# Zero products on TensorE in two mixture-of-experts phases, and a reordered router and base sum in the second of them

## Chip, cores and metric

One Trainium2 chip, all eight cores. Every core runs the same program on its own 512 tokens of 128 channels and exchanges nothing with the others. The metric is the device time in microseconds of the slowest core, the median of the runs; a second figure, the span, is one core's time from its first to its last instruction.

## What is computed

Eight stages, each followed by adding the stage's input and a layer norm over the 128 channels: attention, experts, attention, a feed-forward stage, attention, experts, attention, experts. The diff touches the first experts stage ("phase 0") and the last ("phase 3"):

```
# phase 0: 8 experts of width 352, the best 2 of (softmax + bias), weighted by their softmax
out[t] = sum over chosen e of  silu(c x w1[e]) * (c x w3[e]) @ w2[e],      c = softmax weight
# phase 3: 8 experts of width 512, the best 2, weights renormalised to cw
h     = new_gelu(x @ w1[e].T + b1[e])
out_e = h @ w2[e].T + b2[e]
output = output + cw[:, e:e+1] * out_e
x = layernorm(x + output)
```

## The kernel before, in words

The tokens lie along the 512 columns, channels along the partitions. A product in nearly full float32 precision is made of three f32r matmuls (`product`, lines 738 to 740): high part by high part, and two with a low part. Everything that goes in must thus be split: the high part is made by ScalarE (ACT), the low part by VectorE (DVE) or GpSimd (POOL). The order on each engine is written out by hand; engines meet only at semaphores, and each engine takes its instructions in order.

**Zero products.** `keep_clock_up` (line 70) issues matmuls of a 128x128 by a 128x512 bf16 tile of zeros into a PSUM bank that is free at that point. They compute nothing that is used.

**Phase 0** (`experts0_phase`). The hidden width of all experts is cut into 22 units of 128. `first(k)` makes gate and up of unit k (six matmuls), `second(k)` adds the unit's part of the output into `out_bank` (three matmuls). PE's order: transposes of x (line 953), router, first(0) to first(3), transposes of the coefficients, ten zero products, and a loop over k from 4 to 27 with first(k) while k < 22 and second(k - 6) from k = 6; ahead of these the coefficient rows of an expert (line 944), and at k = 6, before first(6), twelve zero products. first(k) waits until DVE has scaled unit k - 2 (`scaled`, line 1100). second(k) waits until DVE has made the unit's low part (line 1104). After the loop PE waits for the sum (`acc_ready`, DVE line 1141), transposes it (line 987), and issues 18 zero products. DVE takes the norm's statistics from the transposed banks, and the next attention starts when all engines are through (its first PE line is 265).

**Phase 3** (`experts3_phase`). 32 units, four an expert. PE: transposes of x (line 1509), router, then for k from 0 to 35: first(k) (three matmuls into one of four banks) while k < 32, and second(k - 4) from k = 4 (three matmuls into one of two output banks). first(k) and second(k) wait for the low part `lo` of unit k - 4 (DVE line 1658). ACT makes the gelu of unit k (line 1568) and then the high part of unit k - 1 (line 1549); every fourth high part is DVE's (line 1654). The ranking of the router (`Routing.piece`, lines 763 to 808) is cut into six pieces that DVE makes at units 0 to 5, each ahead of the unit's low part. At k = 8 PE transposes the coefficients (line 1526, ahead of second(4)). At k = 9 it makes the base product b2 by coefficients (line 1530) into `c_bank`. DVE adds x to it into `misc` after the low part of unit 9 (line 1662) and so frees `c_bank`. The coefficient rows of expert 0 (line 1505) go into the same bank at k = 10 and wait for that, with two zero products ahead of them, those of expert 1 at k = 11, the others at every fourth k. ACT copies each to SBUF (line 1555). DVE then multiplies an expert's output by its rows (line 1615) and adds it to `misc` (1618, for the last expert into `acc`, 1620). At the end PE waits for `acc` and transposes it (line 1537); norm and store follow.

The waits ahead of the coefficient rows, as they stand:

```
if e == 0:
    pe.wait_ge(pick_ready, 1)
    pe.wait_ge(coefT_parts_ready, 1)
    pe.wait_ge(base_read, 1)
else:
    pe.wait_ge(c_ready, e)
```

Of the kernel before, what the change touches and what calls it, by code (L numbers as in the profile page):

```python
# [69 lines left out]
def keep_clock_up(nc, bank, const, times):  # L70

    for _ in range(times):
        nc.tensor.matmul(bank, const["zeros"][:, 0:P], const["zeros"][:, :], start=True, stop=True)  # L73


def attention_phase(nc, semaphores, name, x_sb, cats, params, const, causal, alibi, pre_norm, residual, prefetch,
# [767 lines left out]
def experts0_phase(nc, semaphores, x_sb, weights, const, small, I):  # L844
# [5 lines left out]
    with ctx:  # L850
# [72 lines left out]
        @block.tensor  # L923
        def _(pe):
            def first(k):

                wait_weights(pe, k)
                if 2 <= k < EARLY + 2:
                    pe.wait_ge(early_read, min(k - 1, EARLY))
                elif k >= EARLY + 2:  # L930
                    pe.wait_ge(scaled, k - 1)
                for bank, at in ((g_bank, GATE), (u_bank, UP)):
                    m = product(nc, bank[k % 2][:, :], w_parts, x_parts, (slice(None), k % WRING, at),
                                (slice(None), slice(None)), True, True)
                m.then_inc(hid_psum, 1)

            def coefficient_rows(n):

                if n >= 2:
                    pe.wait_ge(c_ready, n - 1)  # L940
                if n == KINDS // 2:
                    pe.wait_ge(pick_ready, 2)
                for i, part in enumerate(coefT_parts):
                    m = nc.tensor.matmul(c_bank[n % 2][:, :], pick[:, n, :], part[:, :], start=(i == 0), stop=(i == 1))
                m.then_inc(c_psum, 1)

            def second(k):
                pe.wait_ge(hid_lo, k + 1)
                product(nc, out_bank[:, :], w_parts, hid[k % HRING], (slice(None), k % WRING, DOWN),
                        (slice(None), slice(None)), k == 0, k == UNITS0 - 1).then_inc(hid_used, 1)  # L950

            for t in range(NT):
                m = nc.tensor.transpose(misc[:, t * P:(t + 1) * P], x_sb[:, t, :], ident[:, :])
            m.then_inc(xT_psum, 1)
            keep_clock_up(nc, out_bank[:, :], const, 3)
            pe.wait_ge(*const["small_loaded"])
            pe.wait_ge(xT_ready, 1)
            for t in range(NT):
                m = nc.tensor.matmul(logits[:, t, :], xT[:, t * P:(t + 1) * P], router[:, :], start=True, stop=True)
            m.then_inc(logits_psum, 1)  # L960
            keep_clock_up(nc, out_bank[:, :], const, 2)
            pe.wait_ge(x_parts_ready, 1)
            for k in range(EARLY):
                first(k)

            pe.wait_ge(coef_ready, 1)
            for t in range(NT):
                m = nc.tensor.transpose(misc[0:E8, t * P:(t + 1) * P], coef[:, t, :], ident[:, :])
            m.then_inc(coefT_psum, 1)
            keep_clock_up(nc, out_bank[:, :], const, 10)  # L970
            pe.wait_ge(pick_ready, 1)
            pe.wait_ge(coefT_parts_ready, 1)
            ahead = 0
            for k in range(EARLY, UNITS0 + LAG):
                for _ in range(2):
                    if ahead < KINDS and first_unit[ahead] <= k + 1:
                        coefficient_rows(ahead)
                        ahead += 1
                if k == LAG:
                    keep_clock_up(nc, out_bank[:, :], const, 12)  # L980
                if k < UNITS0:
                    first(k)
                if k >= LAG:
                    second(k - LAG)
            pe.wait_ge(acc_ready, 1)
            for t in range(NT):
                nc.tensor.transpose(y_banks[t][:, 0:D], acc[:, t * P:(t + 1) * P], ident[:, :]).then_inc(y_psum, 1)
            pe.wait_ge(c_ready, KINDS)
            keep_clock_up(nc, c_bank[0][:, :], const, 18)

        @block.scalar
# [391 lines left out]
def experts3_phase(nc, semaphores, x_sb, weights, const, small, I, out, stored):  # L1383
# [4 lines left out]
    with ctx:  # L1388
# [80 lines left out]
        def _(pe):  # L1469
# [24 lines left out]
            def coefficient_rows(e):  # L1494

                if e == 0:
                    pe.wait_ge(pick_ready, 1)
                    pe.wait_ge(coefT_parts_ready, 1)
                    pe.wait_ge(base_read, 1)
                else:  # L1500
                    pe.wait_ge(c_ready, e)
                if e < 2:
                    keep_clock_up(nc, c_bank[:, :], const, 2)
                for n, part in enumerate(coefT_parts):
                    m = nc.tensor.matmul(c_bank[:, :], pick[:, e, :], part[:, :], start=(n == 0), stop=(n == 1))  # L1505
                m.then_inc(c_psum, 1)
# [12 lines left out]
            for k in range(UNITS + HT3):  # L1519
                if k < UNITS:  # L1520
                    first(k)
                if k == 8:

                    pe.wait_ge(coef_ready, 1)
                    for t in range(NT):
                        m = nc.tensor.transpose(misc[0:E8, t * P:(t + 1) * P], coef[:, t, :], ident[:, :])
                    m.then_inc(coefT_psum, 1)
                if k == 9:
                    pe.wait_ge(coefT_ready, 1)
                    nc.tensor.matmul(c_bank[:, :], b2[:, :], coefT[:, :], start=True, stop=True).then_inc(base_psum, 1)  # L1530
                if k >= HT3:
                    second(k - HT3)
                if k >= 10 and (k % HT3 == 2 or k == 11):
                    coefficient_rows(0 if k == 10 else k // HT3 - 1)
            pe.wait_ge(acc_ready, 1)
            for t in range(NT):
                nc.tensor.transpose(hid_bank[t][:, 0:D], acc[:, t * P:(t + 1) * P], ident[:, :]).then_inc(y_psum, 1)
# [2 lines left out]
        def _(act):  # L1540
# [24 lines left out]
            for k in range(UNITS):  # L1565
                e, i = k // HT3, k % HT3
                act.wait_ge(hid_psum, k + 1)
                nc.scalar.activation(hid_bank[k % 4][:, :], hid_bank[k % 4][:, :], ACT.Gelu_apprx_tanh,  # L1568
                                     bias=b1[:, k:k + 1]).then_inc(gelu_done, 1)
                if k >= 1 and hi_on_act(k - 1):  # L1570
                    hi_part(k - 1)
                if k == 1:
                    split_hi(1, 1)
                if k == 4:
                    act.wait_ge(*const["small_loaded"])
                    nc.scalar.activation(pick[:, :, :], small["m3_pick"][:, :].rearrange("e (s c) -> e s c", s=E8),
                                         ACT.Copy).then_inc(pick_ready, 1)
                if k == 8:
                    act.wait_ge(coefT_psum, 1)
                    nc.scalar.activation(coefT[:, :], misc[0:E8, :], ACT.Copy).then_inc(coefT_ready, 1)  # L1580
                if k == 10:
                    rows_of(0)
                if k > 10 and i == 3:
                    rows_of(e - 1)
            rows_of(E8 - 1)
# [21 lines left out]
        def _(dve):  # L1607
            V = nc.vector

            def add_expert(e):  # L1610

                dve.wait_ge(out_psum, e + 1)
                dve.wait_ge(c_ready, e + 1)
                dve.drain()
                V.tensor_tensor(weighted[:, :], out_bank[e % 2][:, :], c_rows[e % 2][:, :], ALU.mult).then_inc(out_read, 1)  # L1615
                dve.drain()
                if e < E8 - 1:
                    V.tensor_tensor(misc[:, :], misc[:, :], weighted[:, :], ALU.add)
                else:
                    V.tensor_tensor(acc[:, :], misc[:, :], weighted[:, :], ALU.add).then_inc(acc_ready, 1)  # L1620
# [9 lines left out]
            dve.wait_ge(*const["small_loaded"])  # L1630
            for k in range(UNITS):
                e, i = k // HT3, k % HT3
                if k < 6:
                    if k == 0:
                        dve.wait_ge(exp_ready, 1)
                    m = routing.piece(dve, k, by_expert(rank), None, coef[:, :, :], True)
                    if k == 5:
                        m.then_inc(coef_ready, 1)
                if k == 8:
                    dve.wait_ge(coefT_ready, 1)  # L1640
                    V.tensor_copy(coefT_parts[0][:, :], coefT[:, :])
                    dve.drain()
# [1 line left out]
                                    ALU.subtract).then_inc(coefT_parts_ready, 1)  # L1644
                if k == 11:
                    add_expert(0)
                if i == 0 and e >= 3:
                    add_expert(e - 2)
                hi, lo = hid[e % 2][i]
# [6 lines left out]
                if e >= 2:  # L1656
                    dve.wait_ge(out_psum, e - 1)
                V.tensor_tensor(lo[:, :], hid_bank[k % 4][:, :], hi[:, :], ALU.subtract).then_inc(lo_ready, 1)  # L1658
                if k == 9:

                    dve.wait_ge(base_psum, 1)
                    V.tensor_tensor(misc[:, :], c_bank[:, :], xT[:, :], ALU.add).then_inc(base_read, 1)
            add_expert(E8 - 2)
            add_expert(E8 - 1)
            rows = [bank[:, 0:D] for bank in hid_bank]
# [550 lines left out]
```

## Time and profile before

| what | us |
| --- | --- |
| median of 3 runs (482.31 to 518.02) | 482.88 |
| the profiled execution | 483.43 |
| span of its slowest core (core 7) | 481.6 |
| span of the fastest cores (1 and 5) | 472.5 |
| PE busy on core 7 | 434.7 |
| DVE, ACT, POOL busy on core 7 | 291.3, 271.0, 163.9 |

The profiled execution's time is 1.8 us more than the span of its slowest core; that part lies ahead of the first instruction and behind the last. All times in the rows are from the start of the span of their core. "Granted clock" is the share of TensorE's full clock (2.4 GHz) that the chip granted in a stretch: 1.00 is 2.4 GHz, 0.50 is 1.2 GHz, and a figure between is a mean of the two over the stretch. A matmul that has another right behind it shows the time of its way through the array, 0.39 us for 512 columns; the distance between two starts is what each costs.

### The profile page before, as it was taken

Reading aid. Unit: us, or ns where it says so; the run is one execution under the profiler, and the core shown is the slowest. Engines: PE = TensorE matmul, PEld = TensorE weight load, DVE = VectorE, ACT = ScalarE, POOL = GpSimd, SP = SyncE. Lnnn points to the kernel's source line nnn. Section 1 sums busy time; section 2 is a strip of 40 time slices with the busy share of each in tenths; the row PEclk is TensorE's granted clock in tenths of the full one; section 3 lists DMA queues with packets and bytes.
Section 4 is the critical chain, followed back from the end, with each engine's and each line's share of the span. In section 5 each row is a group of like instructions: output and inputs, shape, how many; then the busy total and the mean of one; then the engine's idle time right before and its main releaser. Section 6 shows DMA issues by size and latency. Waiting matters only on the chain. (4 is left out here: it accounts for less than half of the span.)

```text
span 481.6 us, 8809 instructions; the slowest of 8 cores (472.5 to 481.6 us)
## 1 busy us (share of the span) xinstructions
PE 434.7 (90%) x2301; PEld 279.3 (58%) x2301; DVE 291.3 (60%) x637; ACT 271.0 (56%) x515; POOL 163.9 (34%) x209
## 2 busy tenths in 40 slices
PE   7899999896999989899889989998889989889992
PEld 2564553463666647767547745564576745547771
DVE  6588771459599846666154224666667625746675
ACT  1377667386566615766557332373477654835771
POOL 4200002159599402033425201263323343734400
PEclk9999999998799989999999999999999999978997
DMA  7438910000000007450000002000739000000000
GB/s 220 141 72 189 315 50 1 1 1 2 0 1 0 3 0 261 128 181 1 2 1 2 0 1 83 1 1 0 260 85 316 22 0 2 1 1 1 2 0 22
DMA packets 17206, 28.53 MB, mean 59 GB/s; under 512 B 2660, under 2 KB 14448, under 8 KB 16520
## 3 DMA queue, kind: packets, MB, share of 16 engines
q1 hardware_dynamic: 16724, 27.26, 18.8%
q10 hardware_dynamic: 436, 0.73, 0.6%
q8 instruction: 21, 0.34, 0.3%
q14 instruction: 25, 0.20, 0.1%
HBM read 15.92 MB, written 0.26 MB: 34 GB/s over the span
## 5 line engine op out<-in xcount | busy, mean ns | idle before, releaser
L650 DVE TENSOR_REDUCE a_maxima<-a_banks 128x1 f32<-128x512 f32 (+1 forms) x160 | 95.9, 633 | 35.5 <-PE a_banks L327 25.3
L503 ACT ACTIVATE a_probs<-a_banks 128x512 f32<-128x512 f32 (+2 forms) x160 | 82.2, 565 | 33.6 <-PE a_banks L347 31.7
L324 PE MATMUL a_banks<-a_k_maskT,a_qT 128*128 128x512 f32 (+1 forms) x160 | 68.4, 431 | 0.0
L347 PE MATMUL a_banks<-a_q_shiftT,a_k_maskT 128*128 128x512 f32 (+1 forms) x192 | 65.1, 376 | 3.2 <-ACT a_q_shiftT L497 3.0
L551 POOL TENSOR_SCALAR_AFFINE_SELECT a_probs<-a_probs 128x128 f32<-128x128 f32 (+1 forms) x84 | 27.4, 330 | 65.6 <-ACT a_probs L503 64.3
L324 PEld LDWEIGHTS a_banks<-a_k_maskT,a_qT 128*128 128x128 f32 x160 | 30.3, 190 | 22.6 <-issue 21.4
L365 PE MATMUL a_banks<-a_probs,v_heads 128*32 128x512 f32 (+3 forms) x384 | 39.0, 496 | 0.0
L347 PEld LDWEIGHTS a_banks<-a_q_shiftT,a_k_maskT 128*128 128x128 f32 x192 | 34.3, 190 | 8.2 <-issue 6.4
L73 PE MATMUL a_banks<-zeros 128*128 128x512 bf16 x137 | 35.3, 402 | 0.9 <-PEq L2139 0.8
L1658 DVE TENSOR_TENSOR m_hid_lo<-m_hid_bank,m_hid_hi 128x512 fp32r<-128x512 f32 x32 | 21.6, 688 | 20.5 <-ACT m_hid_hi L1549 13.9
L1071 POOL TENSOR_TENSOR m_up<-m_gate,m_up 128x512 f32<-128x512 f32 x21 | 29.6, 1413 | 8.6 <-ACT m_gate L1049 8.4
L1568 ACT ACTIVATE m_hid_bank<-m_hid_bank,m_b_sb 128x512 f32<-128x512 f32 x32 | 21.2, 665 | 15.8 <-PE m_hid_bank L740 15.8
L1063 POOL TENSOR_TENSOR m_w_lo<-weights,m_w_hi 128x384 fp32r<-128x384 f32 x20 | 25.8, 1295 | 9.5 <-ACT m_w_hi L996 9.5
L738 PE MATMUL m_out_bank<-m_hid_hi,m_w_hi 128*128 128x512 f32 x59 | 24.9, 423 | 2.8 <-DVE m_hid_lo L1104 1.8
L1019 ACT ACTIVATE m_hid_hi<-m_up 128x512 fp32r<-128x512 f32 x22 | 13.9, 632 | 20.1 <-PE m_out_bank L740 16.0
L740 PE MATMUL m_out_bank<-m_hid_hi,m_w_lo 128*128 128x512 f32 x59 | 24.0, 408 | 0.0
L739 PE MATMUL m_out_bank<-m_hid_lo,m_w_hi 128*128 128x512 f32 x59 | 23.9, 405 | 0.0
L327 PE MATMUL a_banks<-mask_qk_sb,ident_b_sb 128*128 128x128 f32 (+1 forms) x96 | 23.2, 242 | 0.0
L73 PEld LDWEIGHTS a_banks<-zeros 128*128 128x128 bf16 x137 | 13.6, 103 | 16.1 <-issue 5.6
L1601 POOL TENSOR_TENSOR m_w_lo<-weights,m_w_hi 128x512 fp32r<-128x512 f32 x15 | 20.0, 1336 | 7.1 <-ACT m_w_hi L1542 5.4
L1104 DVE TENSOR_TENSOR m_hid_lo<-m_up,m_hid_hi 128x512 fp32r<-128x512 f32 x22 | 21.7, 996 | 0.9 <-ACT m_hid_hi L1019 0.9
L636 DVE RECIPROCAL a_r_sum<-a_banks 128x16 f32<-128x16 f32 x12 | 3.1, 256 | 28.4 <-PE a_banks L265 28.4
(367 smaller groups left out, 955.4 us busy)
## 6 DMA issues: line engine op xcount, KB each, us to landing
a_k_maskT<-zeros SPq DMA_DIRECT2D x9, 1024.0 KB, 7.9
weights<-in_m_w SPq DMA_DIRECT2D x1, 4224.0 KB, 18.0
weights<-in_m_w SPq DMA_DIRECT2D x2, 2048.0 KB, 13.1
a_k_maskT<-a_kT SPq DMA_DIRECT2D x36, 64.0 KB, 2.0
weights<-in_f_h SPq DMA_DIRECT2D x2, 1024.0 KB, 9.7
weights<-in_m_w SPq DMA_DIRECT2D x1, 960.0 KB, 5.6
a_tables<-in_rope ACTq DMA_DIRECT2D x1, 512.0 KB
a_tables<-in_rope SPq DMA_DIRECT2D x1, 512.0 KB, 4.9
```

What stands on the lines that cost most here:

```text
L73: nc.tensor.matmul(bank, const["zeros"][:, 0:P], const["zeros"][:, :], start=True, stop=True)
L324: m = nc.tensor.matmul(out, qT[g][:, t * P:(t + 1) * P], k_maskT[g][:, j:j + heads, 0:k_len[t]], start=True, stop=not on_pe)
L347: m = nc.tensor.matmul(bank, k_maskT[g][:, j, kt * P:(kt + 1) * P], q_shiftT[pair % 2][:, S - lens[kt]:S], start=True, stop=not masked_on_ ...
L365: m = nc.tensor.matmul(banks[R * j:R * j + R, ACC, S - lens[kt]:S], v_heads[:, kt, g * HG + j, :], probs[:, n % RING, at:at + lens[kt]], s ...
L503: nc.scalar.activation(probs[:, n % RING, 0:width], banks[:, st_bank[n], 0:width], ACT.Exp, scale=exp_scale).then_inc(exp_done, 1)
L551: nc.gpsimd.affine_select(first, first, pattern=[[0, len(at)], [1, P]], compare_op=ALU.is_ge, fill=0.0, base=0, channel_multiplier=-1).the ...
L650: m = V.tensor_reduce(maxima[pair % 2][:, t, blocks[0][1] % 2:blocks[-1][1] % 2 + 1], bank[:, 0:len(blocks) * k_len[t]].rearrange("p (j k) ...
L738: nc.tensor.matmul(out, wh[at_w], xh[at_x], start=start, stop=False)
L739: nc.tensor.matmul(out, wh[at_w], xl[at_x], start=False, stop=False)
L740: return nc.tensor.matmul(out, wl[at_w], xh[at_x], start=False, stop=stop)
L1063: nc.gpsimd.tensor_tensor(w_parts[1][:, k % WRING, :], raw[:, k, :], w_parts[0][:, k % WRING, :], ALU.subtract).then_inc(w_lo_pool, 1)
L1071: nc.gpsimd.tensor_tensor(up[k % RING][:, :], gate[k % RING][:, :], up[k % RING][:, :], ALU.mult).then_inc(gated_done, 1)
```

## The change

In phase 0: 30 zero products in place of 12 at k = 6; four zero products that add into `out_bank` ahead of second(k - 6) at each k from 22 to 27; and four into `c_bank[0]` before the wait for the sum. In phase 3: DVE makes two pieces of the ranking at each of units 0, 1 and 2; the transposes of the coefficients move to k = 5, with five adding zero products ahead of them; the base product moves behind the rows of experts 0 and 1, with four zero products ahead of it, its result is copied by ACT into `acc` and added by DVE into `misc` at unit 14 (at e = 0 DVE now adds x itself); and nine zero products stand before the wait for the sum.

```diff
+def keep_clock_up_adding(nc, bank, const, times):
+
+    for _ in range(times):
+        nc.tensor.matmul(bank, const["zeros"][:, 0:P], const["zeros"][:, :], start=False, stop=False)
...
@@ phase 0, PE
                 if k == LAG:
-                    keep_clock_up(nc, out_bank[:, :], const, 12)
+                    keep_clock_up(nc, out_bank[:, :], const, 30)
+                if k >= UNITS0:
+                    keep_clock_up_adding(nc, out_bank[:, :], const, 4)
                 if k < UNITS0:
                     first(k)
                 if k >= LAG:
                     second(k - LAG)
+            pe.wait_ge(c_ready, KINDS)
+            keep_clock_up(nc, c_bank[0][:, :], const, 4)
             pe.wait_ge(acc_ready, 1)
             for t in range(NT):
                 nc.tensor.transpose(y_banks[t][:, 0:D], acc[:, t * P:(t + 1) * P], ident[:, :]).then_inc(y_psum, 1)
-            pe.wait_ge(c_ready, KINDS)
             keep_clock_up(nc, c_bank[0][:, :], const, 18)
...
@@ phase 3, PE
                 if e == 0:
                     pe.wait_ge(pick_ready, 1)
                     pe.wait_ge(coefT_parts_ready, 1)
-                    pe.wait_ge(base_read, 1)
                 else:
                     pe.wait_ge(c_ready, e)
+                if e == 2:
+                    pe.wait_ge(base_read, 1)
...
-                if k == 8:
-
+                if k == 5:
+                    keep_clock_up_adding(nc, out_bank[0][:, :], const, 5)
                     pe.wait_ge(coef_ready, 1)
                     for t in range(NT):
                         m = nc.tensor.transpose(misc[0:E8, t * P:(t + 1) * P], coef[:, t, :], ident[:, :])
                     m.then_inc(coefT_psum, 1)
-                if k == 9:
-                    pe.wait_ge(coefT_ready, 1)
-                    nc.tensor.matmul(c_bank[:, :], b2[:, :], coefT[:, :], start=True, stop=True).then_inc(base_psum, 1)
                 if k >= HT3:
                     second(k - HT3)
                 if k >= 10 and (k % HT3 == 2 or k == 11):
                     coefficient_rows(0 if k == 10 else k // HT3 - 1)
+                if k == 12:
+                    keep_clock_up_adding(nc, out_bank[0][:, :], const, 4)
+                    pe.wait_ge(c_ready, 2)
+                    nc.tensor.matmul(c_bank[:, :], b2[:, :], coefT[:, :], start=True, stop=True).then_inc(base_psum, 1)
+            pe.wait_ge(c_ready, E8)
+            keep_clock_up(nc, c_bank[:, :], const, 9)
             pe.wait_ge(acc_ready, 1)
...
@@ phase 3, ACT
-                if k == 8:
+                if k == 6:
                     act.wait_ge(coefT_psum, 1)
                     nc.scalar.activation(coefT[:, :], misc[0:E8, :], ACT.Copy).then_inc(coefT_ready, 1)
                 if k == 10:
                     rows_of(0)
+                if k == 13:
+                    act.wait_ge(base_psum, 1)
+                    nc.scalar.activation(acc[:, :], c_bank[:, :], ACT.Copy).then_inc(base_read, 1)
...
@@ phase 3, DVE
-                if e < E8 - 1:
+                if e == 0:
+                    V.tensor_tensor(misc[:, :], xT[:, :], weighted[:, :], ALU.add)
+                elif e < E8 - 1:
                     V.tensor_tensor(misc[:, :], misc[:, :], weighted[:, :], ALU.add)
...
-                if k < 6:
+                if k < 3:
                     if k == 0:
                         dve.wait_ge(exp_ready, 1)
-                    m = routing.piece(dve, k, by_expert(rank), None, coef[:, :, :], True)
-                    if k == 5:
+                    for n in (2 * k, 2 * k + 1):
+                        m = routing.piece(dve, n, by_expert(rank), None, coef[:, :, :], True)
+                    if k == 2:
                         m.then_inc(coef_ready, 1)
-                if k == 8:
+                if k == 7:
                     dve.wait_ge(coefT_ready, 1)
...
+                if k == 14:
+                    dve.wait_ge(base_read, 1)
+                    dve.drain()
+                    V.tensor_tensor(misc[:, :], misc[:, :], acc[:, :], ALU.add)
...
-                if k == 9:
-
-                    dve.wait_ge(base_psum, 1)
-                    V.tensor_tensor(misc[:, :], c_bank[:, :], xT[:, :], ALU.add).then_inc(base_read, 1)
```

## Rows read from the trace of the kernel before

**Rows 1.** The page: granted clock in 40 equal slices of the span, in tenths.
```profile
PEclk9999999998799989999999999999999999978997
```

**Rows 2.** Span and mean granted clock, by core.
```profile
core 1: 472.5 us, clock 0.986
...
core 7: 481.6 us, clock 0.969
```

**Rows 3.** Core 7 by stretch: length, busy of PE, PEld, DVE, ACT, POOL, then clock, DMA.
```profile
118.80:122.00 3.20, 3.20 (x8) 2.53 (x9) 2.37 (x5) 2.66 (x5) 3.14 (x2) 0.50 0.00 0
122.00:128.40 6.40, 6.40 (x16) 3.74 (x14) 3.22 (x6) 2.61 (x5) 2.70 (x3) 0.59 0.00 0
130.00:163.00 33.00, 33.00 (x132) 23.42 (x131) 30.55 (x39) 21.88 (x42) 30.45 (x23) 1.00 0.00 1
...
172.00:177.60 5.60, 5.56 (x20) 2.05 (x17) 2.44 (x13) 0.70 (x2) 1.01 (x1) 0.73 0.00 0
...
426.50:437.00 10.50, 9.49 (x20) 5.21 (x21) 4.78 (x8) 3.03 (x5) 3.72 (x4) 0.55 0.00 0
```

**Rows 4.** Core 0 by stretch, the same columns.
```profile
116.60:120.00 3.40, 3.37 (x9) 2.69 (x9) 2.57 (x5) 2.69 (x5) 3.35 (x3) 0.56 0.00 0
```

**Rows 5.** By source line, phase 0's first and last transposes: core 0, then core 7.
```profile
L953 PE MATMUL m_misc<-ident_sb,x_sb x4: 272/272/301, 91.1 to 91.5; 128*128 128x128 f32 x4
L987 PE MATMUL m_g_bank<-ident_sb,m_gate x2: 272/286/299, 166.8 to 166.9; 128*128 128x128 f32 x2
...
L953 PE MATMUL m_misc<-ident_sb,x_sb x4: 272/272/302, 93.3 to 93.6; 128*128 128x128 f32 x4
L987 PE MATMUL m_g_bank<-ident_sb,m_gate x2: 299/306/312, 171.4 to 171.5; 128*128 128x128 f32 x2
```

**Rows 6.** Timeline of core 7, PE around k = 6 of phase 0.
```profile
111.72 2.76 PE L73 MATMUL m_out_bank<-zeros 128*128 128x512 bf16 x12
...
118.80 0.77 PE L738 MATMUL m_g_bank<-m_xT_hi,m_w_hi 128*128 128x512 f32 x1 [4.32 <-DVE m_up L1100]
```

**Rows 7.** Timeline of core 7, PE at phase 0's last unit, second(21).
```profile
169.48 0.47 PE L738 MATMUL m_out_bank<-m_hid_hi,m_w_hi 128*128 128x512 f32 x1 [0.95 <-DVE m_hid_lo L1104]
```

**Rows 8.** Timeline, PE at the hand-over to attention: core 1, then core 7.
```profile
167.54 0.41 PE L987 MATMUL m_g_bank<-ident_sb,m_gate 128*128 128x128 f32 x2 [0.94 <-DVE m_gate L1141]
...
172.35 0.63 PE L265 MATMUL a_banks<-ident_sb,x_sb 128*128 128x128 f32 x4 [0.30 <-PEq L850]
...
177.86 0.63 PE L265 MATMUL a_banks<-ident_sb,x_sb 128*128 128x128 f32 x4 [0.30 <-PEq L850]
```

**Rows 9.** By source line, phase 3's first and last transposes: core 1, then core 7.
```profile
L1509 PE MATMUL m_misc<-ident_sb,x_sb x4: 272/273/299, 398.9 to 399.2; 128*128 128x128 f32 x4
L1537 PE MATMUL m_hid_bank<-ident_sb,m_acc x4: 272/286/306, 465.5 to 465.9; 128*128 128x128 f32 x4
...
L1509 PE MATMUL m_misc<-ident_sb,x_sb x4: 272/272/301, 404.3 to 404.7; 128*128 128x128 f32 x4
L1537 PE MATMUL m_hid_bank<-ident_sb,m_acc x4: 272/273/301, 474.5 to 474.9; 128*128 128x128 f32 x4
```

**Rows 10.** Timeline of core 1, PE in the first third of phase 3.
```profile
406.41 0.47 PE L738 MATMUL m_hid_bank<-m_xT_hi,m_w_hi 128*128 128x512 f32 x1 [1.28 <-DVE m_hid_lo L1658]
...
416.44 1.12 PE L1530 MATMUL m_c_bank<-m_coefT,m_b_sb 8*128 8x512 f32 x2
...
422.04 0.59 PE L73 MATMUL m_c_bank<-zeros 128*128 128x512 bf16 x2 [2.19 <-DVE m_misc L1662]
...
423.21 0.50 PE L738 MATMUL m_hid_bank<-m_xT_hi,m_w_hi 128*128 128x512 f32 x1
```

**Rows 11.** Timeline of core 1, DVE in the first third of phase 3.
```profile
405.47 0.69 DVE L1658 TENSOR_TENSOR m_hid_lo<-m_hid_bank,m_hid_hi 128x512 fp32r<-128x512 f32 x1 [2.08 <-ACT m_hid_hi L1549]
...
414.18 0.19 DVE L808 TENSOR_TENSOR m_coef<-m_misc,m_total 128x32 f32<-128x32 f32 x1
```

**Rows 12.** Timeline of core 1, PE at the end of phase 3.
```profile
465.50 0.66 PE L1537 MATMUL m_hid_bank<-ident_sb,m_acc 128*128 128x128 f32 x4 [2.11 <-DVE m_acc L1620]
```

## Prediction, made blind

> **What bounds the kernel now.** I began with the clock line of the page, since the diff adds matmuls that compute nothing. It stands at 9 nearly everywhere and falls at three places: around slices 10 and 11 (near 120 us), slice 15 (near 175 us) and at slices 36 and 39 (near 430 us and at the end) [rows 1]. Next the spans by core: core 7 needs 481.6 us at a mean clock of 0.969, core 1 472.5 us at 0.986 [rows 2]. All cores do the same work, so the eight of them are an experiment ready made: what a fall of the clock costs can be read by setting a core with it beside one without.
>
> The stretches show that the clock has two levels here. In the dense middle of phase 0 it is 1.00 with 132 matmuls in 33.0 us, PE busy throughout; from 118.80 it is 0.50 (1.2 GHz), and then 0.59; from 426.50 again, 0.55 [rows 3]. Each fall follows a stretch in which PE waited: 4.32 us before first(6) of phase 0 [rows 6], 0.95 us before phase 0's last second(21) [rows 7], 2.19 us before the first coefficient rows of phase 3 [rows 10]. In both phases PE is the bound between its waits, so a matmul more or less there moves the end, and so does the clock.
>
> **Part 1, 30 zero products at k = 6.** Twelve take 2.76 us from 111.72 [rows 6]. One alone shows about 0.39, so each further one costs (2.76 - 0.39) / 11 = 0.216 us. Thirty are issued in 30 x 0.216 = 6.5 us and make way at 118.2. The next product started at 118.80, released by DVE, not by PE [rows 6]. So the 18 new ones cost nothing, with 0.6 us to spare; if that cover were gone they would cost up to 18 x 0.216 = 3.9 us.
>
> What they buy: PE is not idle for those 4.32 us, and I expect the clock to stay at 1.00. Price of the fall: phase 0, from its first to its last transposes, takes 171.4 - 93.3 = 78.1 us on core 7, with a low clock over some 10 us, and 166.8 - 91.1 = 75.7 us on core 0 [rows 5], whose low stretch is about 3.4 us long [rows 4]. So 6.8 us of low clock more cost 2.4 us, 0.35 us each. By that rate core 0's own 3.4 us cost 1.2, and core 7's fall costs 2.4 + 1.2 = 3.6 us. Bounds: 2.4 (core 0's fall is free) and 4.9 (24 matmuls [rows 3] of 0.43 for 0.23 us each, all on the path). I take -3.6.
>
> By the Trainium skill (TensorE: Matmul & The Clock Gate, "Back-to-back issue gap") the sustained distance of matmuls of 512 columns in a real stream is about 131 ns. By that figure, as an estimate, the thirty would be over in 3.9 us and leave 3.2 us of idling, and the products of part 2 would be cheaper by 24 x 0.085 = 2.0 us. The trace does not agree, 0.216 us a zero product, and the sum goes by the trace.
>
> **Part 2, four zero products ahead of each of second(16) to second(21).** PE takes its matmuls in order, so these stand in front of the real ones. Before: second(16) starts at 163.8, four units more follow, and second(21) starts at 169.48 after a wait for its low part [rows 7]; a unit without a wait costs 0.70 us. Now every unit costs 3 x 0.233 + 4 x 0.216 = 1.56 us, and with 0.1 us lost at the change between the two kinds of matmul (an estimate: the gaps around the two zero products of rows 10 are of that size) some 1.65. second(16) starts at 163.8 + 0.95 = 164.75, second(21) five units later at 164.75 + 5 x 1.65 = 173.0. Against 169.48 that is +3.5; without the change-over loss it is 164.65 + 7.8 = 172.45, +3.0. The waits for low parts are used up, and behind second(21) come the sum, the transposes and the hand-over, all on the path. Bounds: +1.5, if the products hide better than in order, and +4.2; I take +3.3. The four before the wait for the sum (0.9 us) lie beside DVE's addition (0.94 us of idling ahead of line 987 [rows 8]): 0.
>
> **Part 3, the clock at the hand-over.** From its last transposes of phase 0 to the first of attention core 1 needs 172.35 - 167.54 = 4.8 us and core 7 177.86 - 171.4 = 6.5 us [rows 5, 8]. The 18 zero products hold the barrier up, at either clock. With PE busy without a break from 163.8 on the fall should not come: -1.7 (bounds 0 and -1.7; cores that had no fall win nothing).
>
> **Part 4, the clock in phase 3.** From transposes to transposes core 7 takes 474.5 - 404.3 = 70.2 us, core 1, with no fall, 465.5 - 398.9 = 66.6 [rows 9]. So the fall costs 3.6 us, and core 7 shows it from 426.50 on [rows 3]. It came after the base product (8 rows deep, 1.12 us) and the wait of 2.19 us, both of which leave this place. I take -3.6; bounds 0 and -3.6.
>
> **Part 5, the order in phase 3**, on core 1's times, without a fall. DVE's piece 1 fits into its idling of 2.08 us before the low part of unit 0 [rows 11]. Pieces 2 and 3 put unit 1's low part back by some 0.7 us, pieces 4 and 5 (eight small operations of 0.19 us [rows 11], about 0.27 with their drains) unit 2's by about 2.2. coef is ready near 410.9 in place of 414.4. PE: first(5) at 408.75, five zero products until 410.55 (hidden in the wait), transposes at 411.0, and then no wait any more: second(1) 411.4, first(6) 412.1, and 0.70 us each on to second(6), which ends at 419.1. That is first(8) at 414.9, 1.7 later than before, but with no transposes, base product or wait between there and the rows. The rows of expert 0 need DVE's coefT parts (near 418.4) and find them. Two zero products and the rows take 1.17 us (422.04 to 423.21 [rows 10]), so first(11) starts at 420.3 against 423.21: -2.9. Then come, on the path, four zero products (0.9), the moved base product (1.05) and a change-over: +2.0 at k = 12. Net -1.0. The new wait of the rows of expert 2 for `base_read`: behind it stand first(15) and all that follows on PE. ACT copies the base at about 430.0 (behind the gelu of unit 13 and a high part), PE comes to that wait at about 430.2: just in time. DVE's new addition (0.7) takes the place of line 1662's, and DVE has time there. Bounds: +1.0 (the wait late by 0.5, DVE's delays biting at first(7)) and -2.2; I take -1.0.
>
> **Part 6, nine zero products at the end.** 9 x 0.216 = 1.9 us within the 2.11 us for which PE idles before the last transposes [rows 12]. 0; at a low clock they would need 3.8 and cost 1.7.
>
> **Sum**, against the profiled execution (483.43, its span 481.6, 1.8 around it): -3.6 + 3.3 + 0 - 1.7 - 3.6 - 1.0 + 0 = -6.6, so 476.8. A cross-check from the other end: core 1 (span 472.5 [rows 2]) has no fall but that of phase 0, where it ends 0.7 us after core 0 [rows 5, 8], so that this fall costs it 1.2 + 0.7 = 1.9. It would end at 472.5 - 1.9 + 3.3 - 1.0 = 472.9; core 7 starts phase 0 2.2 us later than core 0 for reasons ahead of the change [rows 5], which gives 475.1, plus 1.8: 476.9. The profiled execution lies 0.55 above the median of 482.88. I give 476.5.
>
> **Rivals.**
> A. The clock falls in phase 3 all the same, on at least one core. For it: the wait of 1.28 us before first(4) stays [rows 10], a new one of 0.8 comes before first(5), and transposes and a wait follow at once. Against: before, no core fell there, and the new zero products stand in it. 476.5 + 3.6 = 480.1. Chance 0.20.
> B. The fall in phase 0 stays on one core, since the gap is 0.6 us still and PE also waits around first(7): 476.5 + 3.6 = 480.1. Chance 0.08.
> C. The other side: zero products don't hold the clock. No fall is saved, and in phase 0's last units every matmul costs 0.43: seven a unit, 3.0 us, so second(21) starts near 164 + 1.7 + 15 = 180.7, +11.2. With part 5's -1.0 the time is 483.4 + 10.2 = 493.6. It turns the change into a loss once some 4 us of that tail run at the low level and no fall is saved. Against it: from 172.00 to 177.60 core 7's PE does little but zero products, and its clock rises there, 0.73 on average [rows 3]. Chance 0.05.
> D. More gain: the products of part 2 hide better (+1.5) and part 5 reaches its bound of -2.2: 476.5 - 1.8 - 1.2 = 473.5. For it: the low parts become ready at DVE's pace, and I may have the start of second(16) too late. Chance 0.12.
>
> **How the numbers follow.** 0.55 for the forecast itself (474.5 to 478.5 its own range), 0.20, 0.08, 0.05 and 0.12 for A, B, C and D. The range for 8 in 10 reaches to D and just over A and B: 473.4 to 481.0. A measurement of this kernel can tell about 2% from no change, that is below 473.2 and above 492.5. Below lies half of D and a little of the forecast's own spread, 0.10; above lies most of C, 0.04; the rest is 0.86.
>
> **What would show it.** In the new profile: clock 1.00 on all cores from 112 to 130 and over 165 to 178, and no idling before first(6) over 0.7 us; second(21) of phase 0 some 3 us later behind its predecessors; phase 0 from transposes to transposes about 78 us on core 7 and the hand-over 4.8; phase 3 about 65.6 us on all cores, with the rows of expert 0 no longer waiting and no wait over 0.3 us before those of expert 2. Phase 3 at 69 us on a core is rival A; a clock of 0.50 beside zero products is C. I am wrong about the sign if the tail of phase 0 costs over 8 us, or if the falls merely move.

## The result: 476.2 us, and the profile after

The changed kernel takes 476.2 us (median of 4 runs, 475.52 to 476.65) against 482.63 us for the kernel before (median of 4; the prediction had 482.88, of the first 3). The ratio is 0.9868, with a 95% interval of 0.9848 to 0.9887: 5.5 to 7.3 us less, and within the 2% of "no change" by the bound used here. The profiled execution took 476.2 us with a span of 474.4, so 1.8 us lie around the span, as before. In some executions the cores of a die run at a lower clock for a long stretch; those are left out of the ratios.

The slowest core is now core 3. It, not core 7, has the late start this time: its phase 0 begins at 93.3 us, where core 7's began before, so the two can be set side by side. The page's clock line, which had four dents [rows 1], has only the one at the very end:

```profile
PEclk9999999999999999999999999999999999999998
```

By core, the span and mean clock (before 472.5 to 481.6 [rows 2]):

```profile
core 0: 471.8 us, clock 0.997
...
core 3: 474.4 us, clock 0.997
...
core 7: 472.1 us, clock 0.997
```

Core 3 by stretch; the columns are those of [rows 3]. The stretches from 118.80 to 128.40 and in phase 3, where core 7 stood at 0.50 to 0.59, are at 1.00:

```profile
111.70:118.80 7.10, 6.67 (x31) 2.87 (x31) 7.10 (x7) 3.22 (x7) 6.91 (x6) 1.00 0.01 2
118.80:128.40 9.60, 9.58 (x38) 6.88 (x39) 8.78 (x13) 7.96 (x16) 8.39 (x6) 1.00 0.01 2
163.00:170.60 7.60, 7.54 (x34) 3.85 (x33) 2.35 (x4) 1.43 (x2) 0.00 (x0) 1.00 0.00 0
404.00:464.00 60.00, 57.22 (x231) 38.91 (x231) 41.93 (x79) 40.16 (x70) 26.98 (x27) 1.00 0.00 1
```

The first and the last transposes of phase 0 and of phase 3 on core 3, by source line (they answer to [rows 5] and [rows 9]):

```profile
L959 PE MATMUL m_misc<-ident_sb,x_sb x4: 273/273/300, 93.3 to 93.6; 128*128 128x128 f32 x4
L997 PE MATMUL m_g_bank<-ident_sb,m_gate x2: 273/286/300, 170.6 to 170.7; 128*128 128x128 f32 x2
...
L1519 PE MATMUL m_misc<-ident_sb,x_sb x4: 272/273/300, 401.7 to 402.1; 128*128 128x128 f32 x4
L1550 PE MATMUL m_hid_bank<-ident_sb,m_acc x4: 272/272/303, 467.3 to 467.7; 128*128 128x128 f32 x4
```

From these the balance of the late core, before (core 7) and after (core 3): phase 0 78.1 to 77.3, from there to phase 3 232.9 to 231.1, phase 3 70.2 to 65.6. That is -0.8 - 1.8 - 4.6 = -7.2 us, the whole difference of the two spans. The small figure for phase 0 hides two large ones, as PE's timeline on core 3 shows. Around k = 6 (see [rows 6]):

```profile
111.73 6.65 PE L73 MATMUL m_out_bank<-zeros 128*128 128x512 bf16 x30
118.82 0.47 PE L744 MATMUL m_g_bank<-m_xT_hi,m_w_hi 128*128 128x512 f32 x1 [0.44 <-DVE m_up L1109]
```

The thirty end 0.44 us before DVE lets first(6) go, at 118.82 as before at 118.80: they are free. Over phase 0's last units (see [rows 7]):

```profile
167.03 0.58 PE L744 MATMUL m_out_bank<-m_hid_hi,m_w_hi 128*128 128x512 f32 x1
167.45 0.39 PE L745 MATMUL m_out_bank<-m_hid_lo,m_w_hi 128*128 128x512 f32 x1
167.69 0.40 PE L746 MATMUL m_out_bank<-m_hid_hi,m_w_lo 128*128 128x512 f32 x1
167.93 1.04 PE L79 MATMUL m_out_bank<-zeros 128*128 128x512 bf16 x4
168.61 0.58 PE L744 MATMUL m_out_bank<-m_hid_hi,m_w_hi 128*128 128x512 f32 x1
...
169.50 1.04 PE L73 MATMUL m_c_bank<-zeros 128*128 128x512 bf16 x4
170.61 0.41 PE L997 MATMUL m_g_bank<-ident_sb,m_gate 128*128 128x128 f32 x2
```

No idling is shown in front of any of them. Each unit takes 168.61 - 167.03 = 1.58 us, against 0.70 for its three real products alone. Those were ready before their turn: DVE made the low part of the last unit by 164.85 + 0.69 = 165.54, and second(21) starts at 168.61, behind the zero products of the queue:

```profile
164.85 0.69 DVE L1113 TENSOR_TENSOR m_hid_lo<-m_up,m_hid_hi 128x512 fp32r<-128x512 f32 x1 [0.89 <-ACT m_hid_hi L1028]
```

In phase 3 (see [rows 10]):

```profile
411.42 0.47 PE L744 MATMUL m_hid_bank<-m_xT_hi,m_w_hi 128*128 128x512 f32 x1 [0.49 <-DVE m_hid_lo L1681]
...
421.69 0.61 PE L73 MATMUL m_c_bank<-zeros 128*128 128x512 bf16 x2
...
422.96 0.47 PE L744 MATMUL m_hid_bank<-m_xT_hi,m_w_hi 128*128 128x512 f32 x1
...
427.27 0.47 PE L744 MATMUL m_out_bank<-m_hid_hi,m_w_hi 128*128 128x512 f32 x1 [0.68 <-DVE m_weighted L1631]
...
428.05 1.04 PE L79 MATMUL m_out_bank<-zeros 128*128 128x512 bf16 x4
429.02 1.12 PE L1545 MATMUL m_c_bank<-m_coefT,m_b_sb 8*128 8x512 f32 x2
430.07 0.50 PE L744 MATMUL m_hid_bank<-m_xT_hi,m_w_hi 128*128 128x512 f32 x1
```

The rows of expert 0 no longer wait: the two zero products before them start at 421.69 right behind second(6). The price stands at the end of the fence, where 2.0 us of zero products and base product lie between second(8) and first(13).

### The profile page after: what moved, and what is told of

Read it like the earlier page. It is cut to its first block and busy times, and to the rows that moved or that the text cites. A ratio compares the mean times of both kernels' runs of the same rounds, so it can differ in the third digit from the quotient of the medians.

```text
span 474.4 us, 8941 instructions; the slowest of 8 cores (471.8 to 474.4 us)
## 1 busy us (share of the span) xinstructions
PE 437.9 (92%) x2365; PEld 279.6 (59%) x2365; DVE 292.7 (62%) x637; ACT 271.6 (57%) x516; POOL 165.0 (35%) x209
## 5 line engine op out<-in xcount | busy, mean ns | idle before, releaser
L557 POOL TENSOR_SCALAR_AFFINE_SELECT a_probs<-a_probs 128x128 f32<-128x128 f32 (+1 forms) x84 | 27.4, 331 | 65.5 <-ACT a_probs L509 64.1
```

The source lines that it names most:

```text
L557: nc.gpsimd.affine_select(first, first, pattern=[[0, len(at)], [1, P]], compare_op=ALU.is_ge, fill=0.0, base=0, channel_multiplier=-1).the ...
```

## Experiments

The question was not whether the sum was right but whether each of its terms was. Every run below gives the time and, from its trace, three lengths on all eight cores: phase 0 from first to last transposes, the hand-over from there to attention's first, and phase 3 from first to last transposes. Since these start and end on one core, they don't depend on how late the core started. Unless said otherwise the edits are against the changed kernel.

**1. The thirty alone**, on the kernel before.

```diff
-                    keep_clock_up(nc, out_bank[:, :], const, 12)
+                    keep_clock_up(nc, out_bank[:, :], const, 30)
```

> The kernel before with one edit, 30 zero products in place of 12 at k = 6 of phase 0. Theory (the products fill a wait that DVE ends, and are free): clock 1.00 from 112 to 164 us on all cores, first(6) starts 9.4 us after first(5) as before, phase 0 from its first to its last transposes takes 74.3 us on every core (75.7 to 78.1 before); the falls at the hand-over (6.5 us on the cores that have it, 4.8 without) and in phase 3 (70.2 or 66.6 us) stay. Time 482.6 - 3.8 = 478.8 us, ratio 0.992. Rival 1 (the fall only moves: less idling here, a fall further on in phase 0): phase 0 stays at 76 to 78 us, time 482 to 483. Rival 2 (this part alone is nearly the whole gain): 476 to 477.

Measured: 479.55 us, ratio 0.9952 (0.9936 to 0.9968). Phase 0 takes 74.2 to 74.4 us on all eight cores, clock 1.00 over 112 to 164. The hand-over has the fall on one core (6.5 us) and not on seven; phase 3 has it on all eight, 70.2 us on six and 67.2 on two. So the lengths are as expected, and the first fall costs 78.1 - 74.3 = 3.8 us on the core that decided before, and 75.7 - 74.3 = 1.4 where it was shortest. The time fell less than expected, by 2.2 us (481.78 to 479.55 on that chip) in place of 3.8. Phase 3's fall, which the expectation had left in, is not the reason. The 3.8 held for a core that starts late and has a long fall of phase 0, and not every execution of the kernel before has one; that is the likely reason, but only the profiled executions show the falls by core. The profiled one here is the fastest of the ten, 477.66, with no late core. Core 2, the one with both falls:

```profile
L953 PE MATMUL m_misc<-ident_sb,x_sb x4: 272/272/302, 91.2 to 91.6; 128*128 128x128 f32 x4
L987 PE MATMUL m_g_bank<-ident_sb,m_gate x2: 273/286/300, 165.5 to 165.6; 128*128 128x128 f32 x2
...
L1509 PE MATMUL m_misc<-ident_sb,x_sb x4: 272/273/299, 398.6 to 398.9; 128*128 128x128 f32 x4
L1537 PE MATMUL m_hid_bank<-ident_sb,m_acc x4: 272/272/303, 468.8 to 469.1; 128*128 128x128 f32 x4
```

**2 and 3. Too few and too many**: 12 and 45 in place of 30.

> The changed kernel with 12 zero products at k = 6 of phase 0, as before, in place of 30. Theory: the fall comes back at 116 to 127 us on every core, and phase 0 takes 77.3 + 1.5 to 3.9 = 78.8 to 81.2 us by the length of the fall, as before the change plus the tail's 3.0. Rival (the products elsewhere keep it up): 77.3 us on most cores.

> The changed kernel with 45 zero products at k = 6 of phase 0 in place of 30. Theory (30 end 0.44 us before the wait does; each further one costs 0.216 us in full): first(6) starts 15 x 0.216 - 0.44 - 0.17 = 2.6 us later, phase 0 takes 79.9 us. Rival (other engines run ahead in the meantime and PE catches up later): under 79 us.

Measured, one execution each: with 12, phase 0 takes 78.6 to 81.3 us, and the time is 479.42; with 45, 79.8 to 79.9 on every core, and 476.87. PE of core 0 with 45 (the trace has 44 of the records):

```profile
109.65 9.66 PE L73 MATMUL m_out_bank<-zeros 128*128 128x512 bf16 x44 [0.16 <-issue]
118.96 0.58 PE L744 MATMUL m_g_bank<-m_xT_hi,m_w_hi 128*128 128x512 f32 x1
```

first(6) starts at 118.96, where the same core of the changed kernel starts it at 116.5. Fifteen more cost 2.5 us (2.6 expected), the 0.6 of cover being used up. Both sides of part 1 are thus shown: with 12 the clock falls, with 45 the queue is late. How few products would do between 12 and 30 was not measured.

**4. No zero products in the tail** of phase 0.

```diff
-                if k >= UNITS0:
-                    keep_clock_up_adding(nc, out_bank[:, :], const, 4)
```

> The changed kernel without the 24 zero products ahead of second(16) to second(21) of phase 0; all else as changed. Theory (they cost 3.0 us on the path and buy only the clock at the hand-over): phase 0 takes 77.3 - 3.0 = 74.3 us on every core; the clock falls again near 168 to 173 us on about five cores of eight, whose hand-over takes 6.5 us in place of 4.8. Time 476.2 - 3.0 + 1.7 = 474.9 us on a core with the fall and 473.2 on one without, 474.5 in the mean. Rival (the tail must be kept warm, its products pay for themselves): 476.2 or more, the fall reaching into the last second products. Second rival (they were never on the path): 476.2 + 1.7 = 477.9.

Measured: 473.07 us, ratio 0.9819 (0.9781 to 0.9857). Phase 0 74.2 to 74.3 us, hand-over 4.8 to 4.9 on all eight cores. Half of my theory fell here (474.5 us was expected): the 24 products cost their 3.0 us, but the fall that they were to keep away doesn't come without them. Core 2 over the hand-over, by stretch and in PE's timeline:

```profile
163.00:170.00 7.00, 6.33 (x29) 2.95 (x29) 3.60 (x15) 0.69 (x2) 1.01 (x1) 1.00 0.00 0
```

```profile
164.16 1.04 PE L73 MATMUL m_c_bank<-zeros 128*128 128x512 bf16 x4
165.27 0.41 PE L995 MATMUL m_g_bank<-ident_sb,m_gate 128*128 128x128 f32 x2
165.51 0.38 PE L995 MATMUL m_u_bank<-ident_sb,m_gate 128*128 128x128 f32 x2
165.73 4.05 PE L73 MATMUL m_c_bank<-zeros 128*128 128x512 bf16 x18
170.08 0.63 PE L271 MATMUL a_banks<-ident_sb,x_sb 128*128 128x128 f32 x4 [0.30 <-PEq L856]
```

Something else keeps the clock up, and the four ahead of the sum are there to suspect.

**5. Eight in the tail, where PE waited anyway** (ahead of second(17) and second(21)).

```diff
-                if k >= UNITS0:
+                if k in (UNITS0 + 1, UNITS0 + LAG - 1):
```

> The changed kernel with the tail's zero products only where PE waited before: four ahead of second(17) and four ahead of second(21), none at the other four units (8 in place of 24). Theory (zero products cost only what they are longer than the wait): phase 0 takes 74.5 us (second(17) 0.2 late at most, taken up by the next wait), clock 1.00 through the hand-over on nearly all cores, which takes 4.8 us. Time 476.2 - 2.8 = 473.4 us. Rival (24 are needed to hold the clock, 8 are too few): phase 0 at 74.5 but a hand-over of 6.5 us on some cores, 475.1. Second rival (the low parts, not the zero products, set the pace of the tail): no change, 476.2.

Measured: 473.88 us, ratio 0.9838 (0.9805 to 0.987); phase 0 74.3 to 74.4, hand-over 4.8 to 4.9 on all cores. Eight products within waits are free, and after run 4 also of no use.

**6. Without the four ahead of the sum**, and without the 24.

```diff
             pe.wait_ge(c_ready, KINDS)
-            keep_clock_up(nc, c_bank[0][:, :], const, 4)
             pe.wait_ge(acc_ready, 1)
```

> The changed kernel without the tail's 24 products and without the four ahead of the wait for the sum. Theory (after the cure of the first fall the clock at the hand-over hangs on these four): phase 0 74.3 us, hand-over 6.5 us on one or more cores (one in eight had it with 30 products alone and none of the rest, five in eight before), time 473.1 to 474.8. Rival (it hangs on where the last fall left off, not on the four): 4.8 us on all cores, 473.1.

Measured: 474.76 us, ratio 0.986 (0.9839 to 0.9881). Hand-over 6.4 to 6.5 us on three cores, 4.8 to 4.9 on five. Core 6, one of the three, by stretch and PE's timeline:

```profile
166.00:173.00 7.00, 5.83 (x21) 2.77 (x23) 3.37 (x14) 0.69 (x2) 1.01 (x1) 0.76 0.00 0
```

```profile
165.88 0.47 PE L744 MATMUL m_out_bank<-m_hid_hi,m_w_hi 128*128 128x512 f32 x1 [0.96 <-DVE m_hid_lo L1110]
...
167.76 0.41 PE L994 MATMUL m_g_bank<-ident_sb,m_gate 128*128 128x128 f32 x2 [0.95 <-DVE m_gate L1147]
168.00 0.55 PE L994 MATMUL m_u_bank<-ident_sb,m_gate 128*128 128x128 f32 x2
168.78 5.18 PE L73 MATMUL m_c_bank<-zeros 128*128 128x512 bf16 x17 [0.22 <-issue]
174.26 0.63 PE L271 MATMUL a_banks<-ident_sb,x_sb 128*128 128x128 f32 x4 [0.30 <-PEq L856]
```

So the fall at the hand-over needs the wait of 0.95 us before the last transposes. The waits before it (0.84 us before second(17), 0.96 before second(21)) are in run 4 too, without a fall. The four products in the last wait remove the fall, at no cost: phase 0 takes 74.3 us with them and without. Whether the 24 alone would hold the clock too, without the four, no run shows.

**7. Phase 3 as it was**, with the changed phase 0 (24 and four zero products in it).

> The changed kernel with phase 3 as it was before (ranking one piece a unit, transposes at k = 8, base product at k = 9, no new zero products there). Theory (phase 3's order gave 1.0 us and its clock 3.6): phase 3 from transposes to transposes takes 66.6 us on cores without a fall and 70.2 on those with one, against 65.6; at least one late core has the fall, so the time is 476.2 + 1.0 + 3.6 = 480.8, 477.5 at the least. Rival (the fall in phase 3 was a follow of the falls before it, by where they put the phase in time; with phase 0 mended none comes): 66.6 us on all cores and 477.2.

Measured: 479.41 us (480.8 expected), ratio 0.9952 (0.9932 to 0.9972). Phase 3 takes 66.6 to 67.2 us on four cores, 68.8 on two, 70.2 and 70.3 on two. The fall stays on five cores (one of them with 0.5 us only), and the rival that it only follows from the earlier ones is out, as there are none before it here.

**8. The new order without its zero products** (five, four and nine taken out).

> The changed kernel without phase 3's new zero products (five at k = 5, four at k = 12, nine at the end); its new order stays. Theory (the order alone removes the wait before the rows of expert 0, and with it the fall): phase 3 takes 65.5 - 1.0 (the four on the path; the five and nine lie in waits) = 64.6 us on every core, clock 1.00 from 404 to 464; time 476.2 - 1.0 = 475.2. Rival (the zero products hold the clock there): a fall as before, phase 3 at 67 to 70 us on most cores, as the measured kernel with 30 products alone shows it (70.2 on six cores), time 478 to 480.

Measured: phase 3 64.6 to 64.7 us on seven cores, 67.7 on one; ratio 0.9896 (0.9844 to 0.9948), the profiled run 476.04; in time, with two executions in the ratio, it does not stand apart from the changed kernel. Both sides had a part: the four at k = 12 cost 0.9 us (from second(8) to first(13) core 5 needs 428.44 - 426.53 = 1.9 us, core 3 of the changed kernel 430.07 - 427.27 = 2.8), and the order alone removes the fall on seven cores. On core 5 the clock falls near 412, behind the wait for coef, and again at 428:

```profile
411.30 0.81 PE L1535 MATMUL m_misc<-ident_sb,m_coef 128*8 128x128 f32 x4 [1.19 <-DVE m_coef L814]
```

```profile
410.00:416.00 6.00, 4.81 (x17) 3.74 (x17) 3.35 (x9) 2.51 (x6) 5.41 (x6) 0.72 0.01 3
428.00:432.00 4.00, 4.00 (x11) 2.79 (x10) 2.58 (x4) 1.66 (x3) 0.25 (x1) 0.58 0.00 0
```

**9. The old order with nine zero products in its wait**, with the changed phase 0.

```diff
                     pe.wait_ge(coefT_parts_ready, 1)
+                    keep_clock_up_adding(nc, out_bank[1][:, :], const, 9)
                     pe.wait_ge(base_read, 1)
```

> The changed phase 0 with phase 3 in its old order, and nine zero products put into the 2.19 us for which PE waits before the rows of expert 0. Theory (the fall comes of that wait alone; the new order is not needed for the clock): phase 3 at 66.6 us on all cores, none at 68 to 70. Rival (the fall comes of the whole stretch, with the base product and the transposes in it, or of the order): 68 to 70 us on some cores still.

Measured (one execution, 476.59 us): phase 3 66.6 to 66.7 us on all eight cores, no fall. PE of core 1:

```profile
421.65 2.12 PE L79 MATMUL m_out_bank<-zeros 128*128 128x512 bf16 x9
424.00 0.59 PE L73 MATMUL m_c_bank<-zeros 128*128 128x512 bf16 x2 [0.23 <-DVE m_misc L1672]
```

The two terms of phase 3 come apart here: nine zero products in the wait are worth the 3.6 us of the clock by themselves, and the new order with its zero products is worth 66.6 - 65.6 = 1.0 us beyond it (1.9 without the four at k = 12, by run 8).

**10 and 11. The base product into a wait.** PE waits for DVE before second(8) (0.68 us in the fence of the changed kernel). The base product goes there, without its four zero products; the tail's 24 are out too.

```diff
+                if k == 12:
+                    pe.wait_ge(c_ready, 2)
+                    nc.tensor.matmul(c_bank[:, :], b2[:, :], coefT[:, :], start=True, stop=True).then_inc(base_psum, 1)
                 if k >= HT3:
                     second(k - HT3)
...
-                if k == 12:
-                    keep_clock_up_adding(nc, out_bank[0][:, :], const, 4)
-                    pe.wait_ge(c_ready, 2)
-                    nc.tensor.matmul(c_bank[:, :], b2[:, :], coefT[:, :], start=True, stop=True).then_inc(base_psum, 1)
```

> The changed kernel without the tail's 24 zero products in phase 0 (measured: 473.07 us), and in phase 3 the base product ahead of second(8), where PE waits 0.7 to 1.1 us for DVE, in place of behind it, without the four zero products. Theory: the four save 1.0 us and the product is hidden for some 0.7 of its 1.05: phase 3 at 65.5 - 1.7 = 63.8 us, time 473.1 - 1.7 = 471.4 us. Rival (its wait for ACT's rows of expert 1 comes late and holds second(8) up, or the clock falls): 64.5 us and more, up to 68 with a fall, time 472.2 to 476.

Measured: only one of six executions enters the ratio (471.57 us), so the kernel was timed again:

> The same kernel as the one with the base product ahead of second(8) and no tail products, timed again in five rounds. Theory: phase 0 at 74.3 us and phase 3 at 63.8 on every core, time 471.4 us, ratio to the kernel before 0.978. Rival (the gain in phase 3 is lost elsewhere): 473 us or more.

Measured: 471.17 us (470.61 to 471.43, five rounds), ratio 0.9783 (0.9763 to 0.9804). Phase 0 74.2 to 74.4 us, phase 3 63.7 to 63.8, on every core. PE of core 1 around the moved product:

```profile
422.16 0.50 PE L744 MATMUL m_hid_bank<-m_xT_hi,m_w_hi 128*128 128x512 f32 x1
...
423.07 1.11 PE L1538 MATMUL m_c_bank<-m_coefT,m_b_sb 8*128 8x512 f32 x2
424.11 0.50 PE L744 MATMUL m_out_bank<-m_hid_hi,m_w_hi 128*128 128x512 f32 x1
```

From first(12) to second(8) are now 1.95 us with the base product in them; on core 1 of the kernel before they were 427.64 - 425.91 = 1.73 without it. By the ratios this version is faster than both the kernel before and the changed one (0.9868, 0.9848 to 0.9887).

**12. Four zero products less ahead of the rows** of experts 0 and 1, against number 11.

```diff
-                if e < 2:
-                    keep_clock_up(nc, c_bank[:, :], const, 2)
```

> The kernel with the base product ahead of second(8) and no tail products, and without the two zero products ahead of each of the coefficient rows of experts 0 and 1 (four in all). Theory (PE is the bound there, so all four are on the path, 0.54 us a pair; the second pair's half is given back to the wait for DVE behind first(12)): phase 3 at 63.8 - 0.5 to 1.1 = 62.7 to 63.3 us, clock 1.00, time 470.3 to 470.9. Rival (the clock falls without them): 66 us on some cores.

Measured: 471.18 us, ratio 0.9786 (0.9762 to 0.981); phase 3 63.4 to 63.6 us on seven cores and 65.1 on core 7, where the clock falls at 423. Most of the expected saving is not there: 0.3 us in place of 0.5 to 1.1, and on core 7 the rival came true. The first pair saves nothing, since PE now waits for DVE's low part before first(11):

```profile
417.66 0.47 PE L744 MATMUL m_hid_bank<-m_xT_hi,m_w_hi 128*128 128x512 f32 x1 [0.49 <-DVE m_hid_lo L1676]
```

It had lain in a wait that it hid. The second pair saves 0.45 us from first(11) to first(12), and 0.19 of it goes to a longer wait before second(8).

## Why the prediction was right, and where it was not

The predicted 476.5 us stands against 476.2. In the profile 6.6 us were forecast and 7.2 measured; the sum came out because most of its terms did, but part 3 gave its gain to products that were not needed for it. (The last dents of [rows 1] are in slices 36, 37 and 40, not 36 and 39; nothing hangs on that.) Step by step:

**Part 1** (-3.6, free of cost): right. Thirty products take (6.65 - 0.39) / 29 = 0.216 us each; the fall was worth 3.8 us on core 7 (run 1), within its bounds of 2.4 and 4.9, and the cover is 0.6 us as predicted: the last of the thirty starts at 118.38 - 0.39 = 117.99 and makes way 0.216 later, 0.6 us before first(6) (the 0.44 of the fence counts from its end). The bound of 4.9 is 24 x 0.20 = 4.8. The Trainium skill (TensorE: Matmul & The Clock Gate, "Back-to-back issue gap") gives about 131 ns as the sustained distance; the trace does not agree, and with 45 products (run 3) PE is 2.5 us late, where 15 x 0.216 - 0.6 = 2.6 was to be expected. By the Trainium skill's figure, as an estimate, all 45 would have been over in 5.9 us, within the 7.1 us up to first(6).

**Part 2** (+3.3): the mechanism was right, the term 0.3 too large. Phase 0 takes 77.3 us with the tail's products and 74.3 without (run 4): +3.0. The unit takes 1.58 us where 1.65 was taken; the change-over loss of 0.1 was an estimate and is nearly not there. The Trainium skill (TensorE: Matmul & The Clock Gate, "Step-by-step: what each phase is for") says that only weight loads are pulled ahead and matmuls keep the program's order. The trace agrees: the last unit's products start at 168.61, 3.1 us after their low part was made, behind the zero ones.

**Part 3** (-1.7): the size was right, the cause that it named was not the one at work. The step that failed is "With PE busy without a break from 163.8 on the fall should not come", which gave the credit to the tail. Run 4 takes the 24 away and no fall comes; run 6 takes the four ahead of the sum away too, and it comes on three cores. Part 2's text priced those four at 0 and gave them no gain. So the forecast of the sum came out right although it charged 3.0 us for a return that four free products bring.

**Part 4** (-3.6) and **part 5** (-1.0): right, and shown apart by run 9 (clock alone: 66.6 us) and the changed kernel (65.6). The steps on the way hold as well. Core 3 stands 401.7 - 398.9 = 2.8 us later than the core 1 of the forecast; less that, first(5) starts at 408.6 (forecast 408.75), first(11) at 420.2 (420.3), and first(13) at 427.3, where core 1 of the kernel before had 428.4 and 1.0 less was forecast. The rows of expert 2 do not wait for `base_read`: they start at 430.3 (430.2). Part 4 gave the gain to the order, as the wait and the base product leave the place. That is so on seven cores of eight (run 8); on the eighth a fall comes without the new zero products, so they have a part that part 4 left out.

**Part 6** (0): right. Without the nine, four and five, phase 3 is shorter by 0.8 to 1.0 on seven cores (run 8), which the four at k = 12 account for. The nine are free: from the last real product to the last transposes core 3 of the changed kernel takes 467.33 - 464.84 = 2.5 us, core 1 of the kernel before 465.50 - 462.99 = 2.5.

**Rivals.** A, a fall in phase 3 all the same, was not seen in the changed kernel; its place was real, as run 8 has a fall on one core by the wait for coef. B did not occur, nor C: run 9's nine products and run 6's missing four show that zero products hold the clock. D's two gains did not come. The late core decides as foreseen in the cross-check: the changed kernel's cores end at 471.8 to 472.6 but for core 3, which starts phase 0 at 93.3 in place of 91.0 to 91.3 and ends at 474.4.

What stays open: how many cores have a fall differs between executions of like stretches (the hand-over: five of eight before, one in run 1, three in run 6), and no run here tells what decides it on one core. So "no core of eight" in one profile is weaker than it looks; for the four ahead of the sum it rests on the profiles of runs 4, 11 and 12, none of 24 cores with the fall.

## What to carry to other kernels

Matmuls of zeros are free as far as the wait they stand in is long, and at the 0.216 us each measured here the number that fits can be worked out from one row; put in front of work that is ready they cost their full length. Where several edits aim at the same stall, take each away by itself, since a right total can hide one that only costs: here the gain was 6.4 us, and the 24 products had taken 3.0 more. Better than filling a wait with zeros is to move real work into it: the base product there, and its four zero products gone, took 1.7 us off phase 3 (65.5 to 63.8).

## What the hardware showed that was not expected

How short the waits are behind which the clock falls: 0.84, 0.96 and 0.95 us at the end of phase 0 (core 6 in run 6, one of three cores of eight with the fall; granted clock 0.76 over 166 to 173), and one of 2.19 us in phase 3 (five to eight cores of eight in the profiles of the old order). And how much the price of a fall at one place differs: 1.4 us on core 0 and 3.8 us on core 7 of the kernel before, with some 3.4 and some 10 us at 1.2 GHz.
